# A recurrent block and a mixture-of-experts block: convolution moved from matrix multiplies to VectorE, expert matmuls reordered, weight-load reuse dropped

## The diff under test

Three things change. The convolution is computed on VectorE: five operations of 512 elements for each of 12 chunks, in place of four matmuls and one ScalarE copy. In the experts a chunk m runs t by t: 32 matmuls (four weight blocks, k inner) into banks 0 to 3, and then the eviction and the activation of this t. The w2 product runs t outer and k inner. The pass that leaves out repeated weight loads is gone, and the weight slots of a chunk are released together at its end.

```diff
 # ph_front
-                    for dtap in range(4):
-                        t_mm(pb[b][:, :], c_diag[:, c, dtap, :],
-                             xhpre[:, c, 3 - dtap:3 - dtap + ST],
-                             start=(dtap == 0), stop=(dtap == 3),
...
-                    a_op(lambda a, c=c, b=b: a.activation(
-                            out=sxh[:, c, :], in_=pb[b][:, :], func=AF.Identity,
-                            bias=c_cb[:, c:c + 1], scale=1.0),
+                    v_op(lambda v, c=c: v.tensor_scalar(
+                            out=convacc[:], in0=xhpre[:, c, 3:3 + ST],
+                            scalar1=c_ccol[:, c, 0:1], scalar2=c_cb[:, c:c + 1],
+                            op0=OP.mult, op1=OP.add),
+                         waits=(dw if c == 0 else []), tag=f"conv{st}")
+                    for dtap in range(1, 4):
+                        v_op(lambda v, c=c, dtap=dtap: v.scalar_tensor_tensor(
+                                out=convacc[:],
+                                in0=xhpre[:, c, 3 - dtap:3 - dtap + ST],
+                                scalar=c_ccol[:, c, dtap:dtap + 1],
+                                in1=convacc[:], op0=OP.mult, op1=OP.add),
                              tag=f"conv{st}")
+                    v_op(lambda v, c=c: v.tensor_copy(
+                            out=sxh[:, c, :], in_=convacc[:]),
...
 # experts, chunk m
-                            for k in range(NC_D):
-                                for j, (q_, t) in enumerate(
-                                        ((0, 0), (0, 1), (1, 0), (1, 1))):
-                                    b = 2 * q_ + t
-                                    t_mm(pb[b][:, :], wq[q_].slot(ql[q_])[:, k, :],
...
-                            for k in range(NC_D):
-                                for j, (q_, t) in enumerate(
-                                        ((2, 0), (2, 1), (3, 0), (3, 1))):
-                                    b = 2 * (q_ - 2) + t
...
                             for t in range(2):
+                                tloc = slice(t * ST, (t + 1) * ST)
+                                pp = (m * 2 + t) % 2
+                                for q_ in range(4):
+                                    for k in range(NC_D):
+                                        t_mm(pb[q_][:, :], wq[q_].slot(ql[q_])[:, k, :],
+                                             xn2[:, k, tloc],
+                                             start=(k == 0), stop=(k == NC_D - 1),
...
+                                # for this t, in order: t1 (ACT, bank 0), gg (DVE, bank 1), t2 (ACT, bank 2),
+                                # ll (DVE, bank 3), g7 (DVE), sg (ACT), p1, lc, p2, as (DVE)
...
+                                bank_guard[0] = ("a", a1)
+                                bank_guard[1] = ("v", S.n["v"] - 1)
+                                bank_guard[2] = ("a", a2)
+                                bank_guard[3] = ("v", S.n["v"])
...
+                            for q_ in range(4):
+                                wq[q_].done(ql[q_])
 # w2 product, group m2
-                            for k in range(E):
-                                for t in range(2):
-                                    b = 4 + t
-                                    t_mm(pb[b][:, :], w2s.slot(li)[:, k, :],
...
                             for t in range(2):
                                 tloc = slice(t * ST, (t + 1) * ST)
                                 b = 4 + t
+                                for k in range(E):
+                                    t_mm(pb[b][:, :], w2s.slot(li)[:, k, :],
+                                         a_s[:, k, tloc],
...
-    _mark_ldweights_reuse(nc)
     return nc
```

More of the change, by code:

```diff
@@ L316, in build_nc @@
                 nc.sbuf_tensor(name, shape, dtp))
-            c_diag = asb("c_diag", [128, NC_H, 4, 128], BF16)
+            c_ccol = asb("c_ccol", [128, NC_H, 4], F32)
+            convacc = asb("convacc", [128, ST], F32)
             xhpre = asb("xhpre", [128, NC_H, 3 + ST], BF16)
@@ L331, in build_nc @@
             wo = WStream([asb(f"wo{j}", [128, 4, 128], BF16) for j in range(4)], "wo", "wo")
-            cw_cnt = g_dma(c_diag[:], d_diag, tag="diag")
+            cw_cnt = g_dma(c_ccol[:], d_ccol, tag="diag")
             wc = cw_cnt
@@ L453, in ph_front @@
                 xh_a = {}
-                xhw = [g for k2 in ("sxh_t", "sxh_v") if (g := guard.get(k2))]
+                xhw_t = guard.get("sxh_t")
                 for c in range(NC_H):
-                    b = c % 2
-                    for dtap in range(4):
-                        t_mm(pb[b][:, :], c_diag[:, c, dtap, :],
-                             xhpre[:, c, 3 - dtap:3 - dtap + ST],
-                             start=(dtap == 0), stop=(dtap == 3),
-                             waits=(bank_wait(b) + (dw if c == 0 else [])),
-                             tag=f"conv{st}")
-                    tcnt = S.n["t"]
-                    a_op(lambda a, c=c, b=b: a.activation(
-                            out=sxh[:, c, :], in_=pb[b][:, :], func=AF.Identity,
-                            bias=c_cb[:, c:c + 1], scale=1.0),
-                         waits=[("t", tcnt)] + (xhw if c == 0 else []),
+                    v_op(lambda v, c=c: v.tensor_scalar(
[9 more added lines that the diff above has]
+                                in1=convacc[:], op0=OP.mult, op1=OP.add),
+                             tag=f"conv{st}")
+                    v_op(lambda v, c=c: v.tensor_copy(
+                            out=sxh[:, c, :], in_=convacc[:]),
+                         waits=([xhw_t] if (c == 0 and xhw_t) else []),
                          tag=f"evconv{st}")
-                    bank_guard[b] = ("a", S.n["a"])
-                    xh_a[c] = ("a", S.n["a"])
-                guard["xhpre_roll"] = ("t", S.n["t"])
+                    xh_a[c] = ("v", S.n["v"])
+                guard.pop("xhpre_roll", None)
                 st_state[st]["xh_a"] = xh_a
@@ L892, in build_nc @@
                                 ql.append(wq[q_].load(srcs))
-                            bias = lambda cb, sb2_: (
-                                sb2_[:, m:m + 1] if shared else cb[:, e, m:m + 1])
-                            for k in range(NC_D):
-                                for j, (q_, t) in enumerate(
-                                        ((0, 0), (0, 1), (1, 0), (1, 1))):
-                                    b = 2 * q_ + t
-                                    t_mm(pb[b][:, :], wq[q_].slot(ql[q_])[:, k, :],
[L900 to L909, removed]
@@ L925, in build_nc @@
-                            for t in range(2):
-                                v_op(lambda v, t=t, b_=bias(c_b3g, c_sb3g): v.scalar_tensor_tensor(
-                                        out=bufA[:, t, :], in0=pb[2 + t][:, :],
-                                        scalar=b_, in1=bufA[:, t, :],
-                                        op0=OP.add, op1=OP.mult),
[L930 to L934, removed]
+                            for t in range(2):
+                                tloc = slice(t * ST, (t + 1) * ST)
[5 more added lines that the diff above has]
+                                             start=(k == 0), stop=(k == NC_D - 1),
+                                             waits=(bank_wait(q_)
+                                                    + ([wq[q_].wait(ql[q_])] if k == 0 else [])
+                                                    + ([xn2_v[(t, k)]] if (e == 0 and m == 0 and q_ == 0) else [])
+                                                    + ([("t", cwb_t)] if (k == 0 and q_ == 0 and t == 0) else [])),
+                                             tag=f"q{q_}{p}{e}{m}{t}")
+                                tc = S.n["t"]
+                                bias = lambda cb, sb2_: (
+                                    sb2_[:, m:m + 1] if shared else cb[:, e, m:m + 1])
+                                a_op(lambda a, pp=pp, b_=bias(c_b1g, c_sb1g): a.activation(
+                                        out=bufA[:, pp, :], in_=pb[0][:, :],
+                                        func=AF.Identity, bias=b_, scale=1.0),
+                                     waits=[("t", tc)], tag=f"t1{p}{e}{m}{t}")
+                                a1 = S.n["a"]
+                                v_op(lambda v, pp=pp, b_=bias(c_b3g, c_sb3g): v.scalar_tensor_tensor(
+                                        out=bufA[:, pp, :], in0=pb[1][:, :],
+                                        scalar=b_, in1=bufA[:, pp, :],
+                                        op0=OP.add, op1=OP.mult),
+                                     waits=[("t", tc), ("a", a1)], tag=f"gg{p}{e}{m}{t}")
+                                a_op(lambda a, pp=pp, b_=bias(c_b1l, c_sb1l): a.activation(
+                                        out=bufB[:, pp, :], in_=pb[2][:, :],
+                                        func=AF.Identity, bias=b_, scale=1.0),
```

(126 more changed lines are left out.)

20 lines of the change are left out of this document (3 added, 17 removed).

## What the kernel has to compute

```python
# attention part (HIDDEN = 1536, K = 4)
u = einsum('ntc,hc->nth', x, W_in); gate, xh = split(u, 2)
xh = conv_b + sum(conv_w[:, k] * xp[:, k:k + T, :] for k in range(4))   # causal, one filter per channel
g = einsum('nth,gh->ntg', xh, W_gates) + b_gates; forget, inp = split(g, 2)
alpha = exp(-8 * softplus(forget_base) * sigmoid(forget))
xs = sqrt(1 - alpha**2 + 1e-6) * sigmoid(inp) * xh
h = scan(alpha, xs)                          # h[t] = alpha[t] * h[t-1] + xs[t]
out = einsum('nth,dh->ntd', gelu(gate) * h, W_out)
# expert part (E = 8 experts, F = 1024, every expert is computed for every token)
h1 = einsum('td,efd->etf', xt, w1) + b1; h3 = einsum('td,efd->etf', xt, w3) + b3
a = swiglu(h1 * h3)                          # g*sigmoid(1.702*g)*(l+1), g and l the even and odd rows, clipped
y = einsum('etf,edf->etd', a, w2) + b2; routed = einsum('te,etd->td', cw, y)
out = routed + shared_expert(xt)             # the shared expert has the same form
# x = x + layernorm(attention(layernorm(x))); x = x + layernorm(experts(layernorm(x)))
```

## The kernel as it stood

| | |
|---|---|
| time, median of two runs | 7130.65 us (7123.43 to 7137.86) |
| profiled execution: its own time | 6793.64 us |
| profiled execution: span of the slowest core | 6792.1 us |
| PE (TensorE) busy | 4601.7 us, 68% |
| DVE (VectorE) busy | 2356.3 us, 35% |
| ACT (ScalarE) busy | 1289.6 us, 19% |
| granted TensorE clock, mean of the slowest core | 0.842 |
| chain that ended last: PE, DVE, ACT, DMA | 55%, 23%, 9%, 6% |

### Its profile

The page is one execution under the profiler, slowest core; times in us unless marked ns, Lnnn a source line. Parts: engine busy times, 40 slices in busy tenths (PEclk is TensorE's granted clock), DMA queues, the critical chain, the costliest instruction groups (busy, mean ns, idle before and its releaser), DMA issues.

```text
span 6792.1 us, 46895 instructions; the slowest of 8 cores (6741.6 to 6792.1 us)
## 1 busy us (share of the span) xinstructions
PE 4601.7 (68%) x16496; PEld 1108.4 (16%) x10600; DVE 2356.3 (35%) x3808; ACT 1289.6 (19%) x1875; POOL 631.3 (9%) x1187
## 2 busy tenths in 40 slices
PE   5555655555666577777777777757777777777775
PEld 1212222121221111111111111111111111111111
DVE  2333323232333433333333333353333333333333
ACT  2334322222232111111111111111111111111111
POOL 1000111010101000100000010000000100010000
PEclk8877887788788788888888888868888888888887
DMA  5434543343333122322222232202222322232221
GB/s 75 69 55 64 81 68 60 60 61 59 58 63 48 25 44 36 55 46 44 42 48 46 36 57 42 41 25 42 48 44 37 57 41 47 39 51 44 42 50 33
DMA packets 179687, 336.30 MB, mean 50 GB/s; under 512 B 19456, under 2 KB 39952, under 8 KB 179312
## 3 DMA queue, kind: packets, MB, share of 16 engines
q0 software_dynamic: 175280, 324.92, 30.2%
q1 hardware_dynamic: 4160, 8.39, 0.3%
HBM read 649.41 MB, written 8.39 MB: 97 GB/s over the span
## 4 chain that ended last, share of the span: by engine, by line
PE 55%; DVE 23%; ACT 9%; DMA 6%; issue 6%; DVEq 1%; POOL 0%; ACTq 0%; POOLq 0%
PE pb L165 55%; DVE bufB L977 3%; DVE bufA L926 3%; DMA wi<-wi_xh 2%; DVE racc L1044 2%; DVE a_s L999 2%; DMA wi<-wi_gate 2%; DVE bufB L994 1%; ACT bufA L918 1%; ACT bufB L970 1%; DMA wg<-wgates 1%; DVE sa L532 1%; DVE bufB L983 1%; DVE sa L517 1%; DVE bufA L933 1%
## 5 line engine op out<-in xcount | busy, mean ns | idle before, releaser
L165 PE MATMUL pb<-xn,wq 128*128 128x512 bf16 x9216 | 2539.1, 431 | 800.7 <-DVE bufB L977 311.2
L165 PEld LDWEIGHTS pb<-xn,wq 128*128 128x128 bf16 x4608 | 495.8, 108 | 2845.9 <-issue 2844.0
L165 PE MATMUL pb<-sxh,wg 128*128 128x512 bf16 x2304 | 598.9, 424 | 380.6 <-ACT ssf L566 352.0
L165 PE MATMUL pb<-a_s,w2s 128*128 128x512 bf16 x2304 | 582.9, 400 | 276.3 <-DVE a_s L999 124.6
L918 ACT ACTIVATE bufA<-pb,c_b1g 128x512 f32<-128x512 f32 x256 | 175.9, 687 | 2157.9 <-PE pb L165 2138.6
L926 DVE SCALAR_TENSOR_TENSOR bufA<-pb,c_b3g,bufA 128x512 f32<-128x512 f32 x256 | 192.0, 750 | 986.0 <-ACT bufA L918 962.8
L165 PE MATMUL pb<-sxnbf,wi 128*128 128x512 bf16 x1152 | 324.3, 429 | 280.7 <-DMA wi<-wi_gate 124.5
L977 DVE SCALAR_TENSOR_TENSOR bufB<-pb,c_b3l,bufB 128x512 f32<-128x512 f32 x256 | 192.1, 750 | 814.4 <-ACT bufB L970 791.3
L165 PEld LDWEIGHTS pb<-sxh,wg 128*128 128x128 bf16 x2304 | 238.9, 106 | 740.4 <-issue 548.7
L970 ACT ACTIVATE bufB<-pb,c_b1l 128x512 f32<-128x512 f32 x256 | 175.9, 687 | 831.6 <-PE pb L165 819.5
L1044 DVE TENSOR_TENSOR racc<-racc,pb 128x512 f32<-128x512 f32 x224 | 153.9, 687 | 436.8 <-PE pb L165 416.4
(11 more groups left out here) (147 smaller groups left out, 3006.5 us busy)
## 6 DMA issues: line engine op xcount, KB each, us to landing
wg<-wgates POOLq DMA_DIRECT2D x192, 384.0 KB, 5.4
wq<-w1g POOLq DMA_DIRECT2D x128, 256.0 KB, 4.2
wq<-w3g POOLq DMA_DIRECT2D x128, 256.0 KB, 4.9
wq<-w1l POOLq DMA_DIRECT2D x128, 256.0 KB, 3.8
wq<-w3l POOLq DMA_DIRECT2D x128, 256.0 KB, 4.6
w2s<-w POOLq DMA_DIRECT2D x128, 256.0 KB, 4.1
wi<-wi_xh POOLq DMA_DIRECT2D x96, 256.0 KB, 3.8
wi<-wi_gate POOLq DMA_DIRECT2D x48, 256.0 KB, 4.5
```

Source lines behind the costliest of these rows:

```text
L165: t.matmul(o, l, r, start=s1, stop=s2),
```

## On the chip

Change in run time: -15.4%.

The changed kernel took 0.8456 of the time of the kernel before (95% interval 0.8403 to 0.851): its runs in that comparison lie at 5746 to 5760 us, those of the kernel before at 6784 to 6855 us (three of the four below 6789). Their medians, 5753 and 6787 us, differ by 1035 us. The medians over all runs are 6169 and 7059 us. In some executions of either kernel the cores of one die or of both had a lower granted clock and took longer (in the profiled one of the changed kernel cores 0 to 3 had 0.820 to 0.839 and 5774.5 to 6015.6 us, cores 4 to 7 had 0.865 to 0.873 and 5722.5 to 5762.6 us), so the times and cores compared here are those without this, and the two of 7131 us from which the forecast starts, 5% above 6787 us and without a clock on record, are not among them.

A forecast was written before the change was run, and what follows sets the result against it. TensorE's own order was taken as the bound in both places. From 7131 us, chunks (-1045), w2 (-185) and convolution (+140) gave 6041 us; 60 us for weight transfers was added, predicting 6100 us, range 5880 to 6480 us.

The forecast's parts named there:

- the expert chunks (1045 us): Expert chunks: 3340 us become 1991 us of matmuls plus 302 us of stops, so 1045 us go.
- the w2 product (185 us): w2 product in the experts: 859 us shrink by 185 us, with one bank emptied while the other is filled.
- the convolution (140 us): Attention part: convolution on VectorE takes about 42 us a stage against 12 us on TensorE, adding about 140 us in all.
- The size of a stop: Expert chunks: each of 288 stops lasts only until bank 0 is read, about 1.05 us, 302 us together.
- The full clock of the new order: Expert chunks: all 9216 matmuls run at 0.216 us each, 1991 us in total.
- Loading the weights every time: Expert matmuls: a weight load for each costs nothing, as 36 gates matmuls with loads took about 0.216 us each.
- some 50 us of low clock: w2 product: some 50 us of low clock remain behind the 125 us of waiting for a_s.
- 29 us in each of four stages: Attention part: the convolution on VectorE adds about 29 us in each of four stages.
- 11 us in each of three: Attention part: the convolution adds about 11 us in each of three stages, where other TensorE work overlaps.
- The 60 us added for weight transfers: Experts: an allowance of 60 us for weight transfers that the faster chunks may now wait for.
- slower a chance of 0.07: Whole kernel: the chance that the change makes it slower, put at 0.07.

## Review

### Why the prediction was right

The prediction named two gains, in the expert chunks (1045 us) and in the w2 product (185 us), and one loss, the convolution (140 us), and forecast 1031 us less. Measured were 1035 us less, from 1035, 187 and 186 us. Its mechanisms held; two of its errors cancelled, and one of its terms rested on a row that stands for the smaller part of its kind. Both are told below. Its forecast in absolute time, 6100 us with a range of 5880 to 6480 us, started from 7131 us, which is 344 us above the 6787 us compared here. So the range does not reach down to 5753 us. It holds the median over all runs, 6169 us, and to that extent by luck: the start was 72 us above the median of the kernel before (7059 us), and the medians differ by 890 and not 1031 us.

**The main cause is the order in which the banks end.** With k as the outer loop all four PSUM banks of 32 matmuls finish together, the next 32 need all four at once, and TensorE stands until ScalarE and VectorE have read the last: 2.25 or 3.8 us idle in three pieces. With k as the inner loop a group needs only bank 0 at its start and the others 8, 16 and 24 matmuls later. With that interchange alone, everything else of the kernel before kept, the expert chunks fell from 3340 to 2331 us and the kernel took 0.8472 of its time. Put back alone in the changed kernel, the k-outer order raised the chunks from 2304 to 2755 us and the time by about 440 us. That the interchange took as much as the whole change (0.8456) is a coincidence: the other two parts, 187 us won in the w2 product and 186 us lost by the convolution, cancel.

**The size of a stop was right.** The prediction took one stop for each of 288 groups, 1.05 us each or 302 us; the trace has 264.3 us, all of it the wait for ScalarE's read of bank 0, or 0.92 us each. It took 1991 us for the matmuls; 2040.1 us were measured, about 0.17 us more for each of the 288 groups (7.07 us against 32 x 0.216 = 6.91 us). The total was forecast as 2293 us and came out at 2304 us. (Against 3340 us its own terms give 1047 us, and for the w2 product 186 us, where it has 1045 and 185.)

**The gain of the chunks has two parts, of nearly equal size.** Idle time fell by 536 us (800.7 to 264.3) and busy time by 499 us (2539.1 to 2040.1). Busy time falls although the number of matmuls is the same, mostly because the granted clock was lower after the stops: a mean of 0.68 to 0.82 in 228 of the 270 stretches of 29 matmuls behind them. In the kernel before, four stretches of matmuls on core 4 (start and end, length, busy us and instructions of PE, PEld, DVE, ACT, POOL, granted clock, DMA share, GB/s):

```profile
4958.40:4966.60 8.20, 8.11 (x29) 1.58 (x14) 1.90 (x3) 0.00 (x0) 0.27 (x1) 0.79 0.69 120
4969.80:4976.20 6.40, 6.40 (x29) 1.36 (x14) 1.79 (x3) 0.63 (x1) 0.00 (x0) 1.00 0.00 0
4981.00:4989.20 8.20, 8.19 (x27) 1.62 (x14) 1.80 (x3) 0.00 (x0) 0.00 (x0) 0.68 0.00 0
...
3068.50:3076.30 7.80, 7.80 (x29) 1.54 (x14) 1.78 (x3) 0.63 (x1) 0.00 (x0) 0.82 0.21 38
```

The first and third stretch begin after the longer stop, 3.8 us of idle time in three pieces, and their granted clock has a mean of 0.79 and 0.68 of full speed: in the third it was 0.50 from 4981 to 4986 us and 1.00 from 4987 us on. The second begins after the shorter stop, 2.25 us, and has 1.00. But the fourth begins after 2.22 us and has a mean of 0.82, and it is the common case. Counted over the timeline of core 4, of the 144 stretches of 29 matmuls behind a shorter stop only 42 took 6.42 us, each at a clock of 1.00, and the others 7.78 us or more at 0.68 to 0.82, with a mean of 7.49 us over all; the 126 behind a longer stop all took 8.1 us or more at 0.70 to 0.79, with a mean of 8.35 us. In the changed kernel all 270 groups of 32 behind its one stop of 0.9 to 1.1 us took 7.07 us at 1.00, and the mean clock over 1400 us is 0.97. The short groups between the stops took time too: in each half a first matmul took 0.38 us on its own and the next two 0.64 us, so that 32 matmuls took 7.44 us busy against 7.07 us now. Over 288 groups that makes 107 us and leaves 392 us for the clock. The durations of the stretches give nearly the same: 1.07 us more than 6.42 us in 144 of them and 1.93 us more in 126 are 397 us. No run isolated this split.

**The full clock of the new order was right, but the rows behind it were not enough.** The prediction put every matmul at 0.216 us and the low clock behind the longer stop alone, from one stretch of 6.42 us behind a shorter stop. That stretch was one of the 42 out of 144. It came out right because the new stops are shorter than either, about 1 us, and none of the 270 groups behind them was slow; with stops of 1.8 us, in the changed kernel with the k-outer order put back, 83 of 265 stretches were.

**Loading the weights every time was free.** The prediction took this from 36 matmuls of the attention part, which ran at 0.216 us each with a load for every one. With only the pass taken away that left out repeated loads, the kernel before took 0.9984 of its time (0.9933 to 1.0035). In that run the 9216 loads of the chunks took 108 ns each on core 4, 973 us in all, and the matmuls of the chunks 2519.2 us busy against 2539.1 us with half the loads. So with 512 columns, where a matmul came every 0.216 us at a granted clock of 1.00 (7.93 us less 0.38 us for one, over 35), a load of about 0.1 us did not show.

**The w2 product** was forecast to lose 185 us and lost 187 us (859.2 to 671.9 us). The forecast was that one bank is emptied while the other is filled, and that the wait for `a_s`, with some 50 us of low clock behind it, stays. The 135 us of waits for `racc` are gone, the 124 us for `a_s` stayed, and the busy time of 548 us is 50 us above 2304 x 0.216. Behind the first of these waits, 6.9 us long, core 4 of the changed kernel had a granted clock of 0.50 from 2567 to 2570 us and 1.00 from 2575 us on. No run changed this order alone. But the product kept its length with the loads put back alone (863 us) and with the order of the chunks changed alone (852 us), and of the changes only its own order is left.

**The convolution was under-priced.** The prediction said about 140 us for moving it to VectorE: 29 us in each of four stages, 11 us in each of three, and none in one. These terms add up to 149 us, and 42 us less 12 us are 30 us, so the sum was itself too low by 9 us or more. With only the convolution put back on TensorE a core took 5536.8 instead of 5722.5 us: it cost 186 us, as 34.1 us on average in four stages, 19.3 us in three, 0.4 us in one, less 8.6 us at the start, where a smaller constant is loaded. The places were right and the sizes low. One chunk of five operations follows the other after 3.75 us in VectorE's timeline of the changed kernel:

```profile
573.37 0.55 DVE L457 TENSOR_SCALAR convacc<-xhpre,c_ccol,c_cb 128x512 f32<-128x512 bf16 x1
574.02 2.46 DVE L463 SCALAR_TENSOR_TENSOR convacc<-xhpre,c_ccol,convacc 128x512 f32<-128x512 bf16 x3
576.58 0.43 DVE L469 CAST sxh<-convacc 128x512 bf16<-128x512 f32 x1
577.12 0.55 DVE L457 TENSOR_SCALAR convacc<-xhpre,c_ccol,c_cb 128x512 f32<-128x512 bf16 x1
```

That is 45 us for twelve and not 42. The three additions took 751 ns each and not 690; the first and the last operation, both put at 500 ns without a row to show it, took 546 and 427 ns; the gaps between the operations make up the rest. In the four stages the cost is then 45 us less the 12 us of TensorE. In the three others TensorE has only the sums for the second norm to do meanwhile, and then stands until VectorE has come to them:

```profile
1322.29 7.03 PE L165 MATMUL pb<-sao,c_onecf 128*1 128x512 f32 x16
1329.16 7.55 PE L165 MATMUL pb<-sa,c_onecf 128*1 128x512 f32 x16
1374.13 2.04 PE L165 MATMUL pb<-row_r,c_ones 1*128 1x512 f32 x2 [37.42 <-DVE row_mr L304]
```

The forecast of 11 us instead of 29 us had 18 us of such work; the rows have 14.4 us. The stop of 37.4 us was 5.5 us with the convolution on TensorE.

**The 60 us added for weight transfers** did not come. No row of the prediction shows them and no run does: no stop of the chunks is put down to a transfer, all 264.3 us are ScalarE's. This allowance was too high by 60 us and the convolution too low by 46 us, so the two errors nearly cancelled. That the forecast change of -1031 us came so close to the measured -1035 us is luck to this extent.

**The denser stream did not lower the clock.** The prediction gave slower a chance of 0.07, and a fall of the clock under more matmuls in a row would have been a way there. In the executions compared it had the higher granted clock: 0.97 over 1400 us of the first expert pass, against 0.88 from 2400 to 3600 us in the kernel before. The clock was lower behind the longer pauses: 0.70 to 0.79 in the stretches behind 3.8 us, 1.00 behind 0.9 to 1.1 us.

**The two choices overlap.** With four banks ending together, finishing one token tile at a time is worth much (3340 to 2755 us); with one bank after the other it is worth little (2331 to 2304 us). Either repairs part of the same stop: the first by a shorter chain of VectorE work in front of the last read, the second by not needing that read yet.

### What to carry to other kernels

When several PSUM banks are filled in turn and then refilled, let each bank finish before the next begins, so that at the restart only one of them has to have been read: here this interchange took 3340 to 2331 us. A shorter stop paid a second time here: 499 of the 1035 us that the chunks won were busy time, by the estimate above 392 us of them from the clock behind the stop. Before a stretch of a trace is taken as the full-speed case, count how many of its kind are as short. Sharing a loaded weight between two matmuls of 512 columns bought nothing here (without it the kernel took 0.9984 of its time), so it is no reason for an order that lets the banks end together. Moving work from an engine to an idle one pays only if nobody waits for its result: the 12 us of convolution matmuls became 45 us of VectorE, and TensorE waited for all of the difference in four stages, for more than half of it in three, and for none in the one where other work filled the time.

### What the runs showed of the hardware that was not expected

- On VectorE a per-partition scalar read from a tile cost about 60 ns for each such operand at 128x512. `scalar_tensor_tensor` took 687 to 692 ns with a constant and 750 to 751 ns with a column of a tile, from PSUM and from SBUF alike; `tensor_scalar` took 427 ns with constants, 486 ns with one column and, on bf16 input, 546 ns with two. The convolution has five such operands for each chunk, by these figures an estimated 5 x 60 ns x 96 = 29 us in all.

Groups of VectorE in the changed kernel, core 4, with a column beside PSUM, with a constant beside PSUM, with two constants and with one column (the forms with two columns and with one beside bf16 stand above):

```profile
L926 DVE SCALAR_TENSOR_TENSOR bufB<-pb,c_b3l,bufB 128x512 f32<-128x512 f32 x256 | 192.1, 750 | 45.6 <-DVE bufA L916 45.6
L960 DVE SCALAR_TENSOR_TENSOR bufB<-bufB,pb 128x512 f32<-128x512 f32 x256 | 175.9, 687 | 29.3 <-DVE bufB L949 0.9
...
L949 DVE TENSOR_SCALAR bufB<-bufB 128x512 f32<-128x512 f32 x288 | 123.0, 427 | 31.2 <-DVE bufA L945 0.9
...
L511 DVE TENSOR_SCALAR ssf<-ssf,c_cvec 128x512 f32<-128x512 f32 x96 | 46.7, 486 | 140.8 <-ACT ssi L569 128.6 <-DVE hcol L539 3.5 <-DVE sgeg L543 3.5
```

- The granted clock also fell behind idle time that was spread over several short pieces with three matmuls between them. Behind 3.8 us in pieces of 1.0, 0.3 and 2.5 us every stretch of 29 matmuls was slow, 7.8 us or more against 6.42 us (126 of 126, at a mean of 0.70 to 0.79). Behind 2.25 us in pieces of 1.1, 0.3 and 0.8 us 102 of 144 were (0.68 to 0.82), behind 1.8 us in pieces of 1.0, 0.5 and 0.3 us 83 of 265 (0.79 to 0.81), and behind one stop of 0.9 to 1.1 us none of 270 groups of 32; those that were not slow all had 1.00. These are counts over the timelines of one core each.
